# Gated cross-attention block on one core: mask of the last tile by TensorE, and the order of work in the last two steps

**Profiler page.** How to read it: one execution, slowest core, us unless ns; L and a number is a source line. 1 busy time by engine, 2 the same in 40 slices (tenths; PEclk the granted TensorE clock), 3 DMA queues, 4 the chain that set the end, 5 groups by cost and what they waited for, 6 DMA issues and landing times.

```text
span 305.0 us, 6572 instructions
## 1 busy us (share of the span) xinstructions
PE 292.4 (96%) x2203; PEld 233.7 (77%) x2203; DVE 230.3 (76%) x497; ACT 235.0 (77%) x898; POOL 183.5 (60%) x181
## 2 busy tenths in 40 slices
PE   8898999999999999999999999999999999998976
PEld 3354666667787888888888888888888888886865
DVE  1669998889899967889975876777775865786553
ACT  2586789977888788898988778868888788877622
POOL 1446685668748696447945687457845686555230
PEclk9999999999999999999999999999999999999999
DMA  6999100000000010000000010000000000000001
GB/s 200 381 391 398 42 17 2 0 1 20 2 2 1 2 34 2 0 2 26 13 0 2 0 38 1 2 0 20 1 2 0 3 18 2 0 2 17 3 0 38
DMA packets 6722, 12.86 MB, mean 42 GB/s; under 512 B 800, under 2 KB 4256, under 8 KB 6688
## 3 DMA queue, kind: packets, MB, share of 16 engines
q1 hardware_dynamic: 6688, 12.43, 11.5%
HBM read 11.38 MB, written 1.05 MB: 41 GB/s over the span
## 4 chain that ended last, share of the span: by engine, by line
PE 70%; DVE 12%; ACT 6%; issue 4%; POOL 3%; DMA 2%; SPq 1%; DVEq 0%; POOLq 0%
PE ps_scores L714 8%; PE ps_attn L762 7%; PE ps_q L416 6%; PE ps_transposed L439 6%; PE ps_kv L416 6%; PE ps_y L460 6%; PE ps_ff L568 5%; PE ps_probs L439 5%; PE ps_y L453 4%; PE ps_q L421 3%; PE ps_ff L590 3%; PE ps_y L469 3%; PE ps_kv L421 3%; PE ps_kv L427 2%; DMA q_raw<-in_wq_dram 2%
## 5 line engine op out<-in xcount | busy, mean ns | idle before, releaser
L970 ACT ACTIVATE probs<-ps_scores,exp_bias,q_scale 128x128 f32<-128x128 f32 x128 | 57.0, 460 | 9.6 <-DVE exp_bias L1276 9.6
L1458 POOL TENSOR_TENSOR q_rot<-q_rot,q_sin 128x512 f32<-128x512 f32 x31 | 40.2, 1296 | 30.6 <-DVE q_sin L1139 30.6
L1538 POOL TENSOR_TENSOR probs<-probs,row_inv 128x512 f32<-128x512 f32 x32 | 36.5, 1139 | 18.9 <-DVE row_inv L1363 18.9
L1436 POOL TENSOR_TENSOR q_scale<-ssq_eps,minus_half 128x4 f32<-128x4 f32 x32 | 36.8, 1151 | 12.8 <-DVE ssq_eps L1326 11.7
L795 ACT ACTIVATE squares<-ps_q 128x128 bf16<-128x128 f32 x128 | 34.0, 288 | 8.9 <-DVE q_sin L1139 5.2
L714 PE MATMUL ps_scores<-kt,qt 128*64 128x128 f32 x512 | 34.4, 276 | 2.6 <-DVE ps_scores L1099 2.6
L762 PE MATMUL ps_attn<-pt,values 128*128 128x256 f32 x128 | 33.4, 383 | 0.0
L714 PEld LDWEIGHTS ps_scores<-kt,qt 128*64 128x64 f32 x512 | 28.0, 137 | 6.3 <-ACT qt L882 3.0
L946 ACT ACTIVATE pt<-ps_probs 128x512 f32<-128x512 f32 x32 | 19.2, 601 | 11.6 <-PE ps_probs L439 11.2
L795 ACT ACTIVATION_READ_ACCUMULATOR squares<-ps_q 128x1 f32 x128 | 27.4, 218 | 0.0
L1447 POOL TENSOR_TENSOR fuse_lo<-fuse,fuse_hi 128x256 fp32r<-128x256 f32 x21 | 15.4, 732 | 20.0 <-ACT fuse_hi L804 20.0
(11 more groups left out here) (201 smaller groups left out, 837.9 us busy)
## 6 DMA issues: line engine op xcount, KB each, us to landing
q_raw<-in_wq_dram SPq DMA_DIRECT2D x4, 512.0 KB, 8.3
o_raw<-in_wo_dram SPq DMA_DIRECT2D x4, 512.0 KB, 12.3
ctx_t<-in_ctx_dram SPq DMA_DIRECT2D x8, 128.0 KB, 2.6
out_dram<-x_sb SPq DMA_DIRECT2D x8, 128.0 KB, 1.7
stage<-in_gate_w_dram SPq DMA_DIRECT2D x2, 384.0 KB, 10.1
stage<-in_up_w_dram SPq DMA_DIRECT2D x2, 384.0 KB, 11.1
x_sb<-in_x_dram SPq DMA_DIRECT2D x1, 768.0 KB, 13.1
stage<-in_down_w_dram SPq DMA_DIRECT2D x2, 384.0 KB, 13.1
```

Source lines behind the costliest of these rows:

```text
L970: last = nc.scalar.activation(probs[:, i, :], ps_s[:, i * P:(i + 1) * P], ACT.Exp, bias=exp_bias[:, i:i + 1], scale=q_scale[:, k % 2, i:i ...
L1436: return nc.gpsimd.tensor_tensor(dst, src, minus_half[:, 0:src.shape[1]], ALU.pow)
L1458: nc.gpsimd.tensor_tensor(q_rot[:, :, :], q_rot[:, :, :], q_sin[:, :, :], ALU.add)\
L1538: nc.gpsimd.tensor_tensor(probs[:, :, :], probs[:, :, :], row_inv[:, :].unsqueeze(2).broadcast_to([P, 4, P]), ALU.mult).then_inc(probs_rea ...
```

**Starting point.**

| | us |
|---|---|
| median of 3 runs (lowest, highest) | 306.92 (306.76, 307.05) |
| the profiled execution | 306.83, its span 305.0 |
| TensorE busy | 292.4 (96%) |
| ScalarE busy | 235.0 (77%) |
| VectorE busy | 230.3 (76%) |
| GpSimd busy | 183.5 (60%) |

**Computes.**

```python
xn = layernorm(x)
q = (xn @ wq).reshape(B, 64, 16, 128)             # 16 heads in 4 groups
k, v = xn @ wk, xn @ wv                           # 4 key/value heads
k_ctx, v_ctx = ctx @ wk_ctx, ctx @ wv_ctx
q, k, k_ctx = rms_norm(q, q_w), rms_norm(k, k_w), rms_norm(k_ctx, k_w)
q, k = rope(q), rope(k)
scores = q @ concat(k_ctx, k).T / sqrt(128) + mask   # 0 for the 64 context keys, causal for the 64 own keys
x = x + tanh(g_xattn) * (softmax(scores) @ concat(v_ctx, v)).reshape(B, 64, 2048) @ wo
y = layernorm(x)
gate = silu(y @ e4m3(gate_w) * gate_scale)
x = x + tanh(g_ffn) * (gate * (y @ e4m3(up_w) * up_scale)) @ e4m3(down_w) * down_scale
```

**Change tried.** Steps 28 to 31 (`MASK_COPIED_UNTIL` on) get their mask by two TensorE matmuls each; the three copies on VectorE and the one on ScalarE are gone. In step 30 (`STEPS - 2`) the tokens `x2n` of tile 6 are turned behind the scores, and VectorE takes their low part behind the bias; TensorE turns the queries of step 31 at the end of its output projection in step 30, where before it did so at the start of step 31. In step 31 (`STEPS - 1`) ScalarE copies these queries (`qt`) first of all, ahead of the attention output; VectorE's gate and fuse of the feed-forward stand behind the bias, ScalarE's `fuse_hi` behind the exponentials, and GpSimd's `fuse_lo` behind the scaling of the probabilities.

```diff
@@ -76,12 +76,17 @@
 WARM_MATMULS, WARM_COLS, KEEP_WARM = 11, 384, 4


-MASK_COPIED_FROM = 12
+MASK_COPIED_FROM, MASK_COPIED_UNTIL = 12, STEPS - GROUPS


 def native(kind, i, t):

     return t < NATIVE_TILES[kind][i]
+
+
+def mask_copied(s):
+
+    return MASK_COPIED_FROM <= s < MASK_COPIED_UNTIL


 def native_output(s):
@@ -639,7 +644,7 @@
                 par, nxt = m % 2, (m + 1) % 2


-                if is_step(u, k) and at_step(u, k) != 0:
+                if is_step(u, k) and at_step(u, k) not in (0, STEPS - 1):
                     pe.wait_ge(q_rot_ready, step(u, k) + 1)

                     if j == 1 and is_tile(u, m + 1):
@@ -688,7 +693,7 @@
                         pe.wait_ge(ks_stored, 1)
                     pe.wait_ge(xn_ready, tile(u, m + 1) + 1)
                     turn(ps_t, [xn[:, i * P:(i + 1) * P] for i in range(KC)]).then_inc(xc_turned, 1)
-                if j == 2 and is_tile(u, m - 1):
+                if j == 2 and is_tile(u, m - 1) and at_step(u, k) != STEPS - 2:
                     pe.wait_ge(x2_ready, tile(u, m - 1) + 1)
                     turn(ps_t, [x2n[:, i * P:(i + 1) * P] for i in range(KC)]).then_inc(x2_turned, 1)
                 if j == 3 and is_tile(u, m + 1):
@@ -702,9 +707,9 @@
                     if isinstance(u, int) and step(u, k) == 0:
                         pe.wait_ge(tables_ready, 6)
                     scores = four(ps_s)
-                    if step(u, k) >= MASK_COPIED_FROM:
+                    if mask_copied(step(u, k)):
                         pe.wait_ge(mask_set, step(u, k) - MASK_COPIED_FROM + 1)
-                    for r in range(2 if step(u, k) < MASK_COPIED_FROM else 0):
+                    for r in range(0 if mask_copied(step(u, k)) else 2):
                         rows = slice(r * LEN, (r + 1) * LEN)
                         nc.tensor.matmul(scores[rows, :, rows], ident_bf[:, rows],
                                          mask[:, :].unsqueeze(1).broadcast_to([P, HPG, LEN]),
@@ -716,6 +721,10 @@
                                                     start=False, stop=(h == HPG - 1), skip_group_check=True)
                     last.then_inc(scores_made, 1)

+                if at_step(u, k) == STEPS - 2:
+                    pe.wait_ge(x2_ready, TILES - 1)
+                    turn(ps_t, [x2n[:, i * P:(i + 1) * P] for i in range(KC)]).then_inc(x2_turned, 1)
+
                 if at_step(u, k) == 0:
                     keys_values(0, -1)

@@ -734,6 +743,12 @@
                     output_high(u, k)
                     if at_step(u, k) != STEPS:
                         output_low(u, k)
+
+
+                if at_step(u, k) == STEPS - 2:
+                    pe.wait_ge(q_rot_ready, STEPS)
+                    pe.wait_ge(x2_lo_ready, TILES - 1)
+                    turn(ps_t, [q_rot[:, h, :] for h in range(HPG)]).then_inc(q_turned, 1)


                 spread_nan(u, k)
@@ -865,6 +880,11 @@
                 if at_step(u, k) == STEPS + 1:
                     tanh_gate(u, FF_LATE[k - 1])

+                if at_step(u, k) == STEPS - 1:
+                    act.wait_ge(q_turned, step(u, k) + 1)
+                    nc.scalar.activation(qt[:, :, :, :], ps_t[:, :].rearrange("p (h r l) -> p r h l", h=HPG, r=2),
+                                         ACT.Copy).then_inc(qt_ready, 1)
+
                 if is_step(u, k - 2):
                     act.wait_ge(attn_made, step(u, k - 2) + 1)
                     if native_output(step(u, k - 2)):
@@ -877,13 +897,13 @@
                             .then_inc(ot_hi_ready, 1)


-                if is_step(u, k) and at_step(u, k) != 0:
+                if is_step(u, k) and at_step(u, k) not in (0, STEPS - 1):
                     act.wait_ge(q_turned, step(u, k) + 1)
                     nc.scalar.activation(qt[:, :, :, :], ps_t[:, :].rearrange("p (h r l) -> p r h l", h=HPG, r=2),
                                          ACT.Copy).then_inc(qt_ready, 1)


-                if is_step(u, k) and step(u, k) >= MASK_COPIED_FROM and j == 2:
+                if is_step(u, k) and mask_copied(step(u, k)) and j == 2:
                     act.wait_ge(exp_ready, step(u, k))
                     act.wait_ge(mask_filled, 1)
                     nc.scalar.activation(four(ps_s), mask_all[:, :].unsqueeze(1).broadcast_to([P, HPG, P]), ACT.Copy)\
@@ -910,7 +930,7 @@
                 square_queries(u, k)

                 after_last = isinstance(u, int) and step(u, k) >= STEPS
-                if not after_last:
+                if not after_last and at_step(u, k) != STEPS - 1:
                     fuse_high(u, FF_LATE.get(k - 1))

                 if j == 2 and is_tile(u, m + 1):
@@ -971,6 +991,9 @@
                                                     bias=exp_bias[:, i:i + 1], scale=q_scale[:, k % 2, i:i + 1],
                                                     accum_out=row_sum[:, i:i + 1])
                     last.then_inc(exp_ready, 1)
+
+                if at_step(u, k) == STEPS - 1:
+                    fuse_high(u, FF_LATE[k - 1])

                 if at_step(u, k) == 0:
                     copy_values(u, k)
@@ -1205,7 +1228,7 @@
                                             ALU.subtract, ALU.mult).then_inc(x2_ready, 1)


-                if is_step(u, k) and step(u, k) >= MASK_COPIED_FROM and j != 2:
+                if is_step(u, k) and mask_copied(step(u, k)) and j != 2:
                     set_mask(step(u, k))


@@ -1232,7 +1255,8 @@
                         .then_inc(kc_var_ready, 1)


-                gate_and_fuse(u, FF_LATE.get(k - 1))
+                if at_step(u, k) != STEPS - 1:
+                    gate_and_fuse(u, FF_LATE.get(k - 1))


                 if j == 2 and is_tile(u, m + 1):
@@ -1278,6 +1302,15 @@

                 if at_step(u, k) == 0:
                     rotate_queries(u, k)
+
+                if at_step(u, k) == STEPS - 1:
+                    gate_and_fuse(u, FF_LATE[k - 1])
+
+                if at_step(u, k) == STEPS - 2:
+                    dve.wait_ge(x2_hi_ready, TILES - 1)
+                    nc.vector.tensor_tensor(x2t[1][:, (m - 1) % 2, :, :].rearrange("p c n -> p (c n)"), ps_t[:, 0:HID],
+                                            x2t[0][:, (m - 1) % 2, :, :].rearrange("p c n -> p (c n)"),
+                                            ALU.subtract).then_inc(x2_lo_ready, 1)


                 if j == 0 and is_tile(u, m + 1) and tile(u, m + 1) >= TOKENS_SPLIT_FROM:
@@ -1481,7 +1514,8 @@
                     add_rotated(u, k)


-                fuse_rest(u, FF_LATE.get(k - 1))
+                if at_step(u, k) != STEPS - 1:
+                    fuse_rest(u, FF_LATE.get(k - 1))


                 if j == 2 and is_tile(u, m + 1):
@@ -1537,6 +1571,9 @@
                     pool.wait_ge(inv_ready, step(u, k) + 1)
                     nc.gpsimd.tensor_tensor(probs[:, :, :], probs[:, :, :],
                                             row_inv[:, :].unsqueeze(2).broadcast_to([P, 4, P]), ALU.mult).then_inc(probs_ready, 1)
+
+                if at_step(u, k) == STEPS - 1:
+                    fuse_rest(u, FF_LATE[k - 1])

                 if at_step(u, k) == 2:
                     pool.wait_ge(ln_var_ready, tile(u, m + 2) + 1)
```

**Estimate beforehand.** No single engine was taken to set the pace; the drain hangs on the scores of step 31. A gain of 1.5 us less 0.2 gives 1.3 us, so 305.6 us, range 305.1 to 306.5.

**Outcome.** Change in run time: -0.49%.

The kernel after takes 305.45 us (median of 6 runs, 305.29 to 305.81), beside 306.84 us for the kernel before on the same chip: a ratio of 0.9951, interval [0.9935, 0.9967], or 1.4 us saved. The profiled execution has a span of 303.5 us, beside 305.0. Some executions, 12 of 52 of the kernel before and 5 of 12 of the one with the new order and copied masks, ran at a mean granted clock of 0.994 in place of 1.00 and took 1.1 to 1.8 us longer; the ratios count them, so small differences are better read from the medians and the traces.

The account below looks back on a forecast made before the run.

Parts of the forecast that it names:

- a sum of 1.3 us: Whole kernel: about 1.5 us gained at the scores of step 31, less 0.2 us, giving 305.6 us.
- The scores of step 31 stand at the head of all that follows, and the mask copy holds them: Step 31, TensorE: scores start near 281.2 instead of 282.77, about 1.5 us gained, after 1.86 us idle that the mask copy ended.
- Two mask matmuls cost 0.22 us a step: TensorE: two added mask matmuls of 256 columns take 0.22 us a step, like four f16 ones of 128 columns.
- Taking the tokens' low part out from ahead of the bias ends the exponentials of step 30 some 0.3 us sooner, and the freed masks of steps 28 and 29 give 0.3 us more: Step 30, VectorE's queue: low part leaves the way to the bias, some 0.3 us; freed masks perhaps 0.3 us more.
- TensorE will wait about 0.5 us in step 30 for the turn of the last queries: Step 30: the turn needs GpSimd's addition (277.60 plus 1.29 us); TensorE waits about 0.5 us, attention ends near 281.0.
- The queries' copy ahead of the attention output is a large part of the gain: Step 31: query copy goes ahead of the attention output's copy; counted within the scores' 1.5 us, no size of its own.
- Gate and fuse behind the bias hold the next feed-forward piece by 0.1 us: Step 31: later gate and fuse, behind the bias, hold the next feed-forward piece by about 0.1 us.
- The way in which it could have ended slower: Turn wait and late fuse cost over 1.5 us together, plus mask matmuls at 0.2 us a step: 307.8 us; slower 0.06.
- its largest term, the scores freed of the mask copy: Step 31: scores start near 281.2 instead of 282.77, a gain of about 1.5 us.

**Why the prediction was right: the last mask was on the way, and one misjudged wait hid another.**

The forecast was 305.6 us (305.1 to 306.5) for a kernel that took 306.9, from a sum of 1.3 us; measured were 305.45 us and 1.4 us. The main cause of the outcome is the mask, above all that of step 31, which TensorE now writes itself in place of waiting for a copy behind the attention output. With the four masks by TensorE and nothing else changed the kernel took 305.89 us (ratio 0.9956, interval [0.994, 0.9972]); with all the rest of the change and the masks copied it took 308.42 us, slower than before (1.0054, [1.0035, 1.0073]). And of the masks it is that of step 31: alone it gave a ratio of 0.9973 [0.996, 0.9987], those of steps 28 to 30 alone 1.0001 [0.9993, 1.001]; in time, 0.7 and 0.1 us. On top of the masks the new order brings the kernel from 305.89 to 305.45 us.

Step by step:

- **The scores of step 31 stand at the head of all that follows, and the mask copy holds them.** Right. TensorE's idle 1.86 us ahead of them is gone, and they start at 280.98 for 282.77. The forecast put them near 281.2, a gain of 1.5 us where it was 1.8. With the masks alone they start at 281.55, 1.22 of the 1.79 us.
- **Two mask matmuls cost 0.22 us a step.** Right: 0.23 us in the chain of waits after.
- **Taking the tokens' low part out from ahead of the bias ends the exponentials of step 30 some 0.3 us sooner, and the freed masks of steps 28 and 29 give 0.3 us more.** The sum of 0.6 us was near what came (0.91 us, 278.03 for 278.94, of which 0.18 were there before step 28), the split was not. With the masks alone, the low part in its old place, these exponentials start at 278.11, beside 278.03 after: the move gave nothing there. The bias comes sooner to VectorE but takes 0.74 us (277.25 to 277.99) in place of 0.43, and in both kernels it ends with GpSimd's addition for the last queries (277.98 after; 278.05 with the masks alone). What was saved in front of it, it spent waiting. It had been so before the change (278.48 plus 0.42, beside an addition that ends at 278.89), so the low part was never what the bias ended with; the exponentials come sooner because that addition does, and the masks alone bring it forward (278.05).
- **TensorE will wait about 0.5 us in step 30 for the turn of the last queries.** Half of what it was, 1.03 us, and for another reason. The forecast had the turn wait for GpSimd's addition, which is done at 277.98; what ends last is VectorE's low part of the tokens (277.92 plus 0.41), which must be taken out of the bank before the queries are turned into it, and which stands behind that slow bias. The attention behind it still ended near 281.0 as forecast (280.9), since TensorE reached the wait sooner: with the scores ahead of the tokens' turn it does not stand before that turn, where with the masks alone it stood 0.75 us. This last is read from the traces; no run moves the tokens' turn alone.
- **The queries' copy ahead of the attention output is a large part of the gain.** This is how the forecast read, and it is not so. With the turn and the copy put back the kernel took 305.59 us (0.9947, [0.9927, 0.9967]), no difference that the timing shows, and 0.16 us in the trace: the copy starts 0.69 us sooner with the change (279.79 for 280.48), but the scores only 0.28 us (280.98 for 281.26), since TensorE is still at the attention that its longer wait pushed back.
- **Gate and fuse behind the bias hold the next feed-forward piece by 0.1 us.** The wait was 0.20 us. What the forecast left out is what the move buys: with gate and fuse put back the kernel took 306.27 us (0.9964, [0.9947, 0.9981]), and its trace from step 28 to the end is 0.68 us longer than with the move. The early turn needs this move: it delays the attention output (280.95, beside 280.28 with the masks alone), and gate and fuse wait behind that output on VectorE; with them ahead of the row maximum the exponentials of step 31 start at 284.69, with them behind it at 283.14. Without the move, the rest of the change is slower than the masks alone (306.27 us for 305.89; 0.3 us in the traces). The move does not need the early turn: with the turn and its copy put back and this move kept, the kernel took 305.59 us.
- **The way in which it could have ended slower** was this wait and late fuse costing over 1.5 us, for 307.8 us. The new order does lose where the mask is still copied: 308.42 us, 1.6 more than before and without any mask matmuls in these steps, with the scores of step 31 at 283.92 behind attention output, its low part and the mask copy, one after the other. TensorE's mask cuts that row: the scores still wait for the turn of their queries, but no longer for the attention output's low part and a copy on VectorE.

So the sum came out because its largest term, the scores freed of the mask copy, was right in kind, and by luck in its size: the wait in step 30 was 0.5 us longer than forecast, and TensorE came to it about that much sooner. Of 1.79 us gained at the scores, 1.50 arrive at the end (the last eight down-projection matmuls start at 299.00 for 300.50), where the forecast had 1.5 and 1.3. The 0.3 us between go to the two ways of waiting for the moved fuse, 0.20 us of TensorE's idleness and the feed-forward's 0.14 us longer run in the chain (1.05 us for 0.91). That last account is read from the chain of waits and not tested.

**What to carry to other kernels.**

In a drain, look for the last small operation that stands on an engine behind the output of the step before: a 0.69 us copy that prepares a PSUM bank was worth 0.7 us in the last step and 0.1 in the three steps before it together, where other waits stood ready. Here, reordering in front of that copy lengthened its queue and cost 1.6 us, and the same order without the copy gained 0.4: cut the dependence first, then reorder. And when an operation is moved on one engine, ask what it uncovers: the bias that came sooner waited for GpSimd instead, and a turn that came sooner pushed back the output that others needed.

What no run shows is whether the copy had to leave VectorE. In the kernel before, VectorE stood idle for 1.86 us until the exponentials of step 30 were done (near 280.8), and the copy went behind the low part of the attention output. Put ahead of it, the copy would end near 281.7, sooner than the queries' copy (281.18 plus 0.61); by these rows I estimate that the scores would start near 281.9, as with the mask of step 31 by TensorE (281.86), with the low part some 0.3 us later.

**What was not expected of the hardware.**

VectorE's bias operation on 128 x 4 elements (`exp_bias<-row_max,q_scale`, both inputs in SBUF) took 0.16 us in step 31 after the change, while GpSimd ran nothing, and up to 0.77 us where GpSimd was in an operation of 0.7 to 1.3 us. In 23 of the 32 steps of the kernel after it ran beside such an operation, and each time it ended within 0.03 us of that operation's end; in the other nine, where GpSimd ran nothing or was within 0.1 us of its end, it took 0.16 or 0.17. Three pairs: 277.25 plus 0.74 beside an addition that ends at 277.98; 263.09 plus 0.69 beside one that ends at 263.76; and, with gate and fuse put back, 284.01 plus 0.64 beside one that ends at 284.63. In the kernel after, for the second pair:

```profile
263.04 0.72 POOL L1480 TENSOR_TENSOR fuse_lo<-fuse,fuse_hi 128x256 fp32r<-128x256 f32 x1 [0.18 <-ACT fuse_hi L819]
...
263.09 0.69 DVE L1300 SCALAR_TENSOR_TENSOR exp_bias<-row_max,q_scale 128x4 f32<-128x4 f32 x1
```

The Trainium skill, page "SBUF — State Buffer", section "Who interferes with whom", states that a VectorE instruction with two SBUF inputs contends with a GpSimd instruction that reads SBUF, and that the pair of ports they share is an exclusive lock. The traces agree that the second comer is held until the first has ended: 0.16 us of work became up to 0.77 us. On a path as short as this one a tiny operation between two engines is priced by what GpSimd is doing at that moment, which is why `fuse_lo` behind the probabilities saves 0.48 us on the bias of step 31 (0.16 for 0.64).
